# Four indirect transfers at a time: GpSimd waits for the last four before it issues the next, in one core's two-layer kernel

**Profile.** The page is one execution under the profiler, slowest core; times in us unless marked ns, Lnnn a source line. Parts: engine busy times, 40 slices in busy tenths (PEclk is TensorE's granted clock), DMA queues, the critical chain, the costliest instruction groups (busy, mean ns, idle before and its releaser), DMA issues.

```text
span 1257.4 us, 22982 instructions
## 1 busy us (share of the span) xinstructions
PE 1046.7 (83%) x7484; PEld 556.9 (44%) x7484; DVE 788.7 (63%) x2469; ACT 650.7 (52%) x1255; POOL 578.4 (46%) x670
## 2 busy tenths in 40 slices
PE   4988589998989898868876967768999789889787
PEld 3612159633424343323322434336889445444433
DVE  5596452578777878886555754674444478667541
ACT  1205442467667667655455643444444467556465
POOL 5274400246464646467388585850000444535463
PEclk7658699999989999998788987888999899889789
DMA  5942257653223233222223032244888353344111
GB/s 144 241 128 63 65 151 216 207 126 73 64 52 85 60 76 69 60 51 62 51 75 90 24 90 52 52 123 144 239 247 248 78 115 94 89 92 120 43 54 41
DMA packets 122552, 130.53 MB, mean 104 GB/s; under 512 B 13968, under 2 KB 105424, under 8 KB 122224
## 3 DMA queue, kind: packets, MB, share of 16 engines
q1 hardware_dynamic: 115872, 116.09, 35.8%
q0 software_dynamic: 6144, 12.60, 4.0%
q10 hardware_dynamic: 432, 0.52, 0.2%
HBM read 83.13 MB, written 52.48 MB: 108 GB/s over the span
## 4 chain that ended last, share of the span: by engine, by line
PE 63%; DVE 17%; issue 6%; another core or an unknown queue 5%; ACT 4%; DMA 2%; SPq 1%; POOL 0%; ACTq 0%; DVEq 0%; POOLq 0%
PE ps_banks L582 9%; PE ps_banks L623 8%; DVE a_neg_max L876 7%; PE ps_banks L628 6%; PE ps_banks L589 5%; PE ps_banks L1784 5%; PE ps_banks L668 3%; PE ps_banks L720 3%; PE ps_banks L726 3%; PE ps_banks L1797 2%; DVE a_masked L882 2%; PE ps_banks L1525 2%; PE ps_banks L1539 2%; PE ps_banks L634 2%
## 5 line engine op out<-in xcount | busy, mean ns | idle before, releaser
L876 DVE TENSOR_REDUCE a_neg_max<-ps_banks 128x1 f32<-128x512 f32 x512 | 324.1, 681 | 101.1 <-PE ps_banks L589 80.3
L771 ACT ACTIVATE a_probs<-ps_banks 128x512 f32<-128x512 f32 x512 | 279.5, 599 | 165.1 <-PE ps_banks L582 135.2
L582 PE MATMUL ps_banks<-q_strip,k_strip 53*128 53x512 bf16 (+3 forms) x1024 | 287.6, 362 | 80.5 <-DVE a_neg_max L876 32.2
L589 PE MATMUL ps_banks<-k_strip,q_strip 51*128 51x512 bf16 (+3 forms) x1024 | 308.9, 374 | 17.6 <-DVE a_neg_max L876 14.7
L882 DVE CUSTOM_DVE_ANT_0 a_masked<-ps_banks,mask_wide 128x384 bf16<-128x384 f32 (+3 forms) x512 | 224.1, 487 | 136.6 <-PE ps_banks L589 88.9
L773 ACT ACTIVATE a_probs<-ps_banks 128x512 f32<-128x512 f32 x256 | 145.0, 600 | 124.6 <-PE ps_banks L540 85.3
L1059 POOL DMA_INDIRECT tokens<-made,at x96 | 93.3, 971 | 162.2 <-DMA made<-work 133.4
L582 PEld LDWEIGHTS ps_banks<-q_strip,k_strip 53*128 53x128 bf16 x1024 | 73.4, 96 | 172.8 <-issue 64.3
L623 PE MATMUL ps_banks<-a_probs,v_aug 128*32 128x512 f32 x1024 | 145.8, 643 | 0.5 <-issue 0.2
L589 PEld LDWEIGHTS ps_banks<-k_strip,q_strip 51*128 51x128 bf16 x1024 | 75.8, 97 | 140.7 <-ACT a_probs L771 56.8
L1021 POOL CAST a_q_parts<-a_q_whole 128x512 bf16<-128x512 f32 x16 | 9.8, 612 | 183.8 <-ACT a_q_whole L812 183.8
(11 more groups left out here) (258 smaller groups left out, 1733.9 us busy)
## 6 DMA issues: line engine op xcount, KB each, us to landing
work<-in_pack SPq DMA_DIRECT2D x40, 450.0 KB, 3.6
q_rows<-a_q_parts SPq DMA_DIRECT2D x96, 128.0 KB
k_rows<-a_k_parts SPq DMA_DIRECT2D x96, 128.0 KB
q_strip<-q_rows SPq DMA_DIRECT2D x64, 192.0 KB
k_strip<-k_rows SPq DMA_DIRECT2D x64, 192.0 KB
work<-in_w SPq DMA_DIRECT2D x32, 256.0 KB, 3.1
sent<-in_zeros SPq DMA_DIRECT2D x14, 512.0 KB, 7.6
work<-sent SPq DMA_DIRECT2D x56, 128.0 KB, 3.3
```

The source lines that it names most:

```text
L582: mm = pe.matmul(sbank[:, at:at + hi - lo], k_now[rows(js, ROW_END), slot, kt * P:(kt + 1) * P], q_now[rows(js, ROW_END), slot, lo:hi], st ...
L589: mm = pe.matmul(mbank[:, at:at + hi - lo], q_next[rows(jm, ROW_SHIFT), slot, qt * P:(qt + 1) * P], k_next[rows(jm, ROW_SHIFT), slot, lo:h ...
L771: act.activation(probs[si // 4 % 2][:, si % 4, :], bank, ACT.Exp).then_inc(sems["probs"], 1)
L876: dve.tensor_reduce(neg_max[:, half, qt, hd:hd + 1], bank, AX.X, ALU.max, negate=True).then_inc(sems["max_out"], 1)
```

**Old kernel.**

- median of 3 runs: 1258.75 us (1258.09 to 1263.35)
- span of the profiled execution: 1257.4 us
- busy: PE, DVE, ACT, POOL: 83%, 63%, 52%, 46%
- chain that ended last, by what it stood on: PE 63%, DVE 17%, issue 6%, "another core or an unknown queue" 5%, ACT 4%, DMA 2%
- indirect sends of the second routing (L1982): 64, 0.97 us each on GpSimd, 560.3 to 847.9 us
- indirect gathers (L1059): 96, 0.96 us each on GpSimd, 262.9 to 1233.0 us; the second layer's 64 from 982.3 us

**Computes.**

```python
xn = _layernorm(x); s = _L0_attn_ref(xn, ...)
g = _silu(_L0_ffn_ref(xn, L0_ffn_Wg, L0_ffn_w1, L0_ffn_w2))   # 16 experts, top 1, capacity 256
x = x + s * g
xn = _layernorm(x); s = _L1_attn_ref(xn, ...)                  # 16 heads of 8, causal, ALiBi
g = _silu(_L1_ffn_ref(xn, ...))                                # 8 experts, top 2
x = x + s * g

# _L1_ffn_ref
logits = xt @ gate_w.T + gate_b
top_v, top_i = jax.lax.top_k(logits, TOP_K)
h0 = jnp.einsum('td,ehd->eth', xt, w0) + b0[:, None, :]
h1 = jnp.einsum('td,ehd->eth', xt, w1) + b1[:, None, :]
act = h0 * jax.nn.silu(h1)
out_all = jnp.einsum('eth,edh->etd', act, w2) + b2[:, None, :]
out = (softmax(top_v)[:, :, None] * take_along_axis(transpose(out_all, (1, 0, 2)), top_i[:, :, None], 1)).sum(1)
```

**Change tried.** GpSimd waits before the fifth of the eight gathers of the second layer until the first four have landed. In the sends it waits before every second tile until all sends of earlier tiles have landed. The first layer's gather (one group of four) is as before, and a send does not wait for a gather.

```diff
                             for i, rows in enumerate(gathered[layer]):
+                                if i > 0:
+
+                                    wait(pool, sems["rows"], n.at("rows") + 16 * QT * i)
                                 for t in range(QT):
                                     pool.indirect_dma_start(rows[:, t, :], None, moe[layer],
...
     def send_pool(pool, g, t):
         if t == GROUPS1[g][0]:
             pool.wait_ge(sems["slots"], g + 1)
+        if t % 2 == 0 and t > 0:
+
+            pool.wait_ge(sems["sent"], 16 * TOP * t)
         for i in range(TOP):
             pool.indirect_dma_start(dram["sent1"], bass.IndirectOffsetOnAxis(ap=at[i][:, t:t + 1], axis=0),
                                     xn_all[:, t, :], None).then_inc(sems["sent"], 16)
```

**Estimate beforehand.** The prediction took waits without a named releaser, in or just behind runs of eight indirect transfers, to bound the kernel where the change acts. It summed 1259 - 25 + 7 = 1241 us, range 1222 to 1261.

**After the run.** The edit saved 4.0% of the run time.

The changed kernel took 1209.8 us (median of 4 runs) beside 1260.0 us for the kernel before: a ratio of 0.960, 95% interval 0.957 to 0.964. Measured once more in a later chip session, it took 1222.3 beside 1255.5 us: 0.971, interval 0.964 to 0.978. Undisturbed runs are compared throughout. The profiled execution of the changed kernel has a span of 1207.6 us, against 1257.4 us.

What follows compares the result with a forecast made beforehand.

Steps and rivals of the forecast that it cites:

- the waits without a named releaser: Inside or just behind runs of eight indirect transfers, the chain stands still; all such waits are 5%, some 63 us.
- The gain, counted as 25 us: In about ten runs of eight, 2 to 4 us back each, 20 to 40 us, counted as 25.
- cost of 7 us: GpSimd's added waits on the path: last sends 3 us, last two or three gathers 2 us each.
- half of each stall would stay: In runs cut in two, a wait begun 5 us in would end some 2 us later rather than 6.
- The guess at the mechanism: Around runs of eight, another queue's small transfers, as likely as not engine code, are held back while GpSimd's keep coming.
- The rival: Stalls come from each indirect transfer, nothing is given back, the added 7 us stand: 1266 us; slower by over 0.5%: 0.10.

**Why the prediction was wrong.**

The main cause of the gain: in the kernel before, GpSimd issues eight (or twelve) indirect transfers in an unbroken run, and towards the end of nearly every such run TensorE, the DVE and ScalarE crawl or stand for 2 to 7 us, after which TensorE's clock is at its lower level for some us more. Breaking the run after four takes most of that away. The stretch from the second layer's first gather to the end shows it most plainly. It takes 275.1 us in the kernel before, 275.6 us with a quarter of the gathered bytes and 281.6 us when only the sends have the wait, but 248.3 and 246.3 us with the wait after four in both places, 249.9 us with a mere 2.6 us pause there, and 254.4 us when only the gathers have the wait. The whole kernel went from 1260.0 to 1209.8 us (0.960), and in a second session from 1255.5 to 1222.3 us (0.971). The prediction was 1241 us, with a range of 1222 to 1261.

- **That the waits without a named releaser belong to the runs of eight, and that four at a time relieves them: right.** With the waits in the sends alone and in the gathers alone the ratios were 0.988 and 0.983, and their product is the 0.971 measured again for both.
- **The gain, counted as 25 us from "about ten runs" with 2 to 4 us each, against a cost of 7 us: the step that failed, by size.** Net, that is 18 us; measured were 50 us, and 33 us in the second session. The next three points say what the 25 us left out: stalls under other names, the half that did not stay, and the clock.
- **Stalls under other names.** The prediction took as the stalls only those pieces that the chain of waits called "another core or an unknown queue", and in the second layer's gathers these were two of any length (3.5 and 5.1 us). But six of the second layer's eight gathers had stalls of 2 to 6 us, many of them named after PE or "issue": at 1034 us the DVE's 6.1 us and ScalarE's 5.2 us were both put down to PE, whose own matmuls then came one at a time. In that stretch TensorE's idle time alone fell by 12.6 us.
- **That half of each stall would stay: wrong.** It was argued that a stall beginning 5 us into a run would last until the first four had landed. The stalls come towards the end of a run of more than four, and mostly did not start at all. Where four gathers and four sends still go out together, a stall of 3.7 us stays, as the prediction had it for such places.
- **The granted clock was left out of the sum.** Against the net 18 us forecast, TensorE's idle time fell by 27 us in the first measurement, and its busy time, which the sum had at nothing, by another 19 us. In the gathers' stretch TensorE's busy time fell from 229.3 to 215.1 us for the same matmuls, at a clock of 0.94 and not 0.88 of full speed: 14.2 us. It came back each time: 215.5 to 216.9 us in the four other profiles with the gathers broken up, 228.8 and 232.7 us in two that have them eight in a row. In the kernel before, each of the eight gathers ends in a spell of 3.4 to 10.2 us at the lower of the two levels (1.2 and 2.4 GHz): before the spell that follows the stall ending at 1034 us, a product of 384 columns took 0.33 us, in it 0.50 us. The spells sum to 66 us before and 28 us after. As TensorE is busy some 0.07 us more for each matmul at the lower level (0.16 against 0.09 us), and 148 matmuls fewer fall there, the clock is worth 10 of the 14 us by estimate; the rest would be matmuls that start one by one in a stall and count as busy for their whole length.
- **Part of the 50 us is luck.** In the stretch with the sends the busy time fell by 5.1 us, and the whole stretch by 19.3 us, in the first profile; in the second session the same program was granted 0.87 there and not 0.91, its busy time was 350.3 us against 343.0 us before the change, and the stretch was 7.4 us shorter. With the second session's ratio, 0.971 x 1260 = 1223 us, the time would lie at the edge of the predicted range, still with the clock's 14 us in the gathers that the sum did not have.
- **The cost of 7 us: there in part, and outweighed.** TensorE does wait 6.5 us for the experts' tokens after the last sends, yet the stretch from the first of those sends to the second layer's first expert product fell from 21.5 to 18.7 us. The price is plain with two at a time, where that wait is 10.3 us and the whole takes 1238.5 us beside 1266.4 us, though its stalls are as few.
- **The guess at the mechanism, transfers of another queue held back while GpSimd's keep coming: not borne out for transfers of instructions.** In the run at 719.6 us two transfers of instructions landed in the middle of the stall, and in the one at 637.8 us none fell within it; the next moved at 650.6 us, when the engines had resumed. Nor does a pile of unmoved data explain it, since a quarter of the bytes changed nothing (1.000), a pause with no wait for landing does what the wait does (0.969 against 0.971), and at 760.3 us of the kernel before no two transfers' data were under way at once after the first, and the DVE still stood for 7.0 us.
- **The rival, that stalls come from each transfer and not from how many go together, with 1266 us:** it fell, as the number of transfers is the same in every run.

What stays open is what in the chip an unbroken run of issues holds up. The traces show the engines slowed, not what they wait for. The length of a run is not the whole condition either. In the first layer, in every kernel here, GpSimd sends sixteen in a row twice. In the run from 76.2 us the DVE and TensorE go on nearly without a wait (the DVE is busy 17.9 of 20.2 us, with one instruction about every 0.6 us); in the one from 120.2 us the DVE stands for 7.0 us and ScalarE for 9.2 us, and nothing in the change touches it, so that a gain may be left there. And with the gathers alone broken up, three groups of four still had stalls of 3.2 to 4.4 us. Whether the number of row descriptors or that of instructions counts was not tried, nor was the shortest break that is enough.

**What to carry to other kernels.**

Don't let GpSimd issue more than about four indirect transfers of 128 rows without a break while the other engines have many short instructions to do: here a wait for the last four, or a pause of 2.6 us filled with a small computation, was worth 3 to 4% of the kernel. Choose the break by what follows, since smaller groups hold up GpSimd's own later work and the last landing. When looking for such stalls, lay the gaps of all engines beside the runs of transfers on the timeline and add them up by run, whatever releaser the profile names, and ask what the gaps did to the granted clock. Measure such a change more than once, as two executions of one program differed by 12 us here, with TensorE's busy time under another granted clock.

**What the runs showed of the hardware.**

- Four indirect transfers in a row (1.26 us each) mostly left the engines alone: from 250 to 550 us of the kernel before, where the first layer's gathers go out by fours, there is not one wait without a named releaser. The exceptions are second groups of four behind a break: one stall of 3.9 us in the changed kernel (the DVE, until 1007.9 us), and three of 3.2 to 4.4 us where the gathers alone were broken up.
- Six in a row gave a stall of 3.7 us, eight 2 to 7 us. Sixteen gave 7 to 9 us once and next to none the other time, when the DVE and TensorE did about one instruction every 0.6 us.
- During such a stall TensorE starts matmuls in steps of about 0.7 us, with nothing in the trace that it waits for, while the DVE and ScalarE stand, mostly until 1 to 2 us after GpSimd's last issue.
- Behind each of the second layer's eight gathers of eight transfers TensorE's granted clock was at the lower level for 3.4 to 10.2 us.
- The stall does not depend on the bytes: 128 or 512 bytes for each row, 5.9 and 6.1 us of the DVE's idle time.
- Four indirect transfers of 64 KB had landed 1.5 to 2.2 us after the end of the last issue where little else moved, and 2.9 to 4.9 us after it beside SyncE's transfers.
- The same program over the same piece was granted a clock of 0.92 in one execution and 0.77 in another, and took 43.0 and 51.6 us.
